# A four-layer graph network: the FFN's first product made turned, half a pair of tiles per step, and the transition reordered

## The diff under test

The first product is turned: blocks of W1 (128x128) are stationary, and the high and low parts of two tiles' att (256 columns) move, so that h1 comes out turned. A step makes half of a pair's h1 (two of four blocks of its features, 24 matmuls of 256 columns), for the tiles two steps ahead. ScalarE adds b1 as a per-partition bias within the ReLU (twice 256 columns) and makes the high part with a copy; VectorE makes the low part from SBUF. The bias addition on VectorE and h1's transposes go. The parts of att are loaded a pair at a time, in pieces of 512 B. In the transition, four first halves are run where two first products were, the loads are reordered, and the second half of the last tile of layer 1, the spreading of g3's rows and the split of W3 move into steps 2 and 3 of the pipeline.

```diff
-                def first_product(n, r):
-                    pe.wait_ge(attS_loaded[r % 2], twice(n, r))
-                    ge(pe, y_ready, n)
-                    product(nc, bank_b[:], attS[r % 2], (w_hi, w_lo), [(c, c) for c in range(KC)]
-                            ).then_inc(h1_done, 1)
-
-                def turn_h1(n):
-                    pe.wait_ge(h1_ready, n + 1)
-                    pe.wait_ge(att_kept, n + 1)
-                    for c in range(KC):
-                        ins = nc.tensor.transpose(turn_h[:, c, :], h1[:, c * P:(c + 1) * P], ident[:])
-                    ins.then_inc(h1T_done, 1)
+                def first_half(i, r, bank=hp[1]):
+                    first, _, b = halves(i, r)
+                    pe.wait_ge(attS_loaded[b], pair_loads(i, r))
+                    ge(pe, att_kept, i - 1)
+                    for s in range(2):
+                        f = slice((first + s) * P, (first + s + 1) * P)
+                        for c in range(KC):
+                            passes = split_passes(w_hi[:, c, f], w_lo[:, c, f],
+                                                  attS[b][0][:, c, :], attS[b][1][:, c, :])
+                            for q, (x, y) in enumerate(passes):
+                                ins = nc.tensor.matmul(bank[:, s * 2 * P:(s + 1) * 2 * P], x, y,
+                                                       start=c == 0 and q == 0, stop=c == KC - 1 and q == 2)
+                    ins.then_inc(h1_done, 1)
...
+                def h1_relu(i, r, bank=hp[1]):
+                    first, _, _ = halves(i, r)
+                    act.wait_ge(h1_done, i + 1)
+                    ge(act, h1T_lo_ready, i)
+                    for c in range(2):
+                        own = slice(c * 2 * P, (c + 1) * 2 * P)
+                        ins = nc.scalar.activation(h1[:, own], bank[:, own], ACT.Relu,
+                                                   bias=b1_col[:, first + c:first + c + 1])
+                    ins.then_inc(h1_ready, 1)
+
+                def h1_hi(i, r):
+                    _, own, b = halves(i, r)
+                    act.wait_ge(h1_ready, i + 1)
+                    ge(act, y_done, whole(i, r) - 2)
+                    nc.scalar.copy(h1T[b][0][:, own, :].rearrange("p c n -> p (c n)"), h1[:]
+                                   ).then_inc(h1T_hi_ready, 1)
...
-                    if live(n, 0):
-                        first_product(n, r)
+                    if live(n, -2) and not (isinstance(n, int) and n == 2):
+                        first_half(n + 2, r + 2)
...
+                    if isinstance(n, int) and n < 5:
+                        second_product(n, r, 0)
+                        second_product(n, r, 1)
+                    if isinstance(n, int) and n == 2:
+                        pe.wait_ge(att_ready, T - 1)
+                        out_sums(T - 1, 1)
+                    if isinstance(n, int) and n == 3:
+                        pe.wait_ge(att_ready, T)
+                        spread_rows(g3)
...
-                    if live(n, 0):
-                        turn_h1(n)
...
-                turn_att(0, 0)
                 pe.wait_ge(w_lo_parts, KC)
-                first_product(0, 0)
+                first_half(0, 0)
                 pe.wait_ge(at.summed, T)
                 ao_.pe_scores(nc, pe, 2 * m, same_graph)
-                turn_h1(0)
+                first_half(1, 1, hp[0])
+                turn_att(0, 0)
                 pe.wait_ge(at.turned_ready, 2 * T)
                 ao_.pe_turn(nc, pe, 2 * m, ident)
+                first_half(2, 2)
+                out_sums(2 * m, 0)
+                pe.wait_ge(ao_.turned_ready, 2 * (2 * m + 1))
+                ao_.pe_scores(nc, pe, 2 * m + 1, same_graph)
                 pe.wait_ge(w_lo_parts, 2 * KC)
-                second_product(0, 0)
-                second_product(0, 1)
-                out_sums(2 * m, 0)
-                ao_.pe_scores(nc, pe, 2 * m + 1, same_graph)
+                second_product(0, 0, 0)
+                second_product(0, 0, 1)
+                turn_att(1, 1)
+                first_half(3, 3)
```

More of the change, by code:

```diff
@@ L961, in gnn_stack_kernel @@
             w_hi = late("w_hi", [P, 4 * KC, D], F32R)
+            attS = [(late("att_hi0", [P, KC, 2 * P], F32R), late("att_lo0", [P, KC, 2 * P], F32R))]
             stage = [w_first, late("w_second", [P, KC, D])]
-            attS = [(late(f"att_hi{b}", [P, KC, P], F32R), late(f"att_lo{b}", [P, KC, P], F32R)) for b in range(2)]
             h1, att_n = late("h1", [P, D]), late("att_n", [P, D])
-            h1T = (late("h1T_hi", [P, KC, P], F32R), late("h1T_lo", [P, KC, P], F32R))
-            g3_terms, res, spare = late("g3_terms", [P, 2, D]), late("res", [P, D]), late("spare", [P, D])
+            h1T_hi0, g3_terms = late("h1T_hi0", [P, KC, 2 * P], F32R), late("g3_terms", [P, 2, D])
+            h1T = [(h1T_hi0, late("h1T_lo0", [P, KC, 2 * P], F32R))]
             w_lo = late("w_lo", [P, 4 * KC, D], F32R)
@@ L1006, in gnn_stack_kernel @@
             g3 = Gat("g3", 3 * KC, agg_3, small_3, wop[1], g3_own, 256, g3_rows, g3_terms, g3_agg, g3_z)
+            g2.wide, g3.wide = wop, (wop[1], shared)
             weights = (w1, w2, W2, W3)
@@ L1044, in by_head, with run3 @@
                 return bank.rearrange("p (h c n) -> p h c n", h=2, c=KC)
-            def run3(eng, step, ahead=0):
-                stop = T // R - (1 if ahead else 0)
+            def run3(eng, step, ahead=1):
+                stop = T // R - ahead
                 for n in range(2, 2 * R):
@@ L1068, in loads, with pair_loads, whole, halves @@
                 return 16 * (t // 2 + 1) if isinstance(t, int) else 8 * (t - r % 2) + 16
-            def twice(t, r):
-                return 32 * (t // 2 + 1) if isinstance(t, int) else 16 * (t - r % 2) + 32
+            def pair_loads(i, r):
+                return 64 * (i // 4 + 1) if isinstance(i, int) else 16 * (i - r % 4) + 64
+            def whole(i, r):
+                return i - r % 2
+            def halves(i, r):
+                first = 2 * (r % 2)
+                return first, slice(first, first + 2), (r // 2) % 2
             @block.sync
@@ L1097, in store, with store_natural @@
                     sp.dma_start(rows(att_lo_rows, s), who[j][:]).then_inc(att_lo_stored, 16)
+                def store(s, j):
+                    store_halves(s, j)
+                    store_natural(s)
+                def store_natural(s):
                     sp.wait_ge(att_b2_made, s + 1)
@@ L1120, in load_split @@
                     for part, source in ((0, att_hi_rows), (1, att_lo_rows)):
-                        sp.dma_start(attS[b][part][:].bitcast(F32).rearrange("p c n -> p (c n)"), rows(source, t)
-                                     ).then_inc(attS_loaded[b], 16)
+                        for j in range(2):
+                            sp.dma_start(attS[b][part][:, :, j * P:(j + 1) * P].bitcast(F32),
+                                         rows(source, t + j).rearrange("p (c n) -> p c n", c=KC)
+                                         ).then_inc(attS_loaded[b], 16)
                 def load_natural(t, b):
@@ L1139, in step3 @@
                         load_natural(n + 2, r % 2)
-                        sp.wait_ge(h1_done, n + 1)
-                        load_split(n + 2, r % 2)
+                        if r % 2 == 1 and live(n, -6):
+                            sp.wait_ge(h1_done, n + 3)
+                            load_split(n + 5, (r // 2 + 1) % 2)
                         sp.wait_ge(x1b_ready, n + 1)
                         load_x1(n + 2, r % 2)
+                    if isinstance(n, int) and n == 3:
+                        store(T - 1, 1)
+                    if isinstance(n, int) and n == 5:
+                        sp.wait_ge(att_hi_stored, 16 * T)
+                        sp.wait_ge(att_lo_stored, 16 * T)
+                        sp.wait_ge(att_stored, 16 * T)
                 m = PAIRS - 1
                 sp.wait_ge(wo_done, 8 * m + 2)
-                load_weights(1)
+                sp.wait_ge(att_hi_stored, 64)
+                sp.wait_ge(att_lo_stored, 64)
+                sp.wait_ge(att_stored, 32)
+                load_split(0, 0)
+                load_natural(0, 0)
                 sp.wait_ge(agg_done, 4 * PAIRS)
-                sp.dma_start(b1_row[:], b1.partition_broadcast(P)).then_inc(rows_loaded, 16)
                 sp.dma_start(gamma_row[:], gamma.partition_broadcast(P)).then_inc(rows_loaded, 16)
@@ L1152, in _ @@
                 sp.dma_start(beta_row[:], beta.partition_broadcast(P)).then_inc(rows_loaded, 16)
+                load_x1(0, 0)
                 sp.wait_ge(wo_done, 8 * m + 4)
[L1154 to L1161, removed]
+                load_weights(1)
+                store_halves(2 * m - 1, 1)
+                sp.wait_ge(wo_done, 8 * PAIRS)
+                load_split(2, 1)
+                store_natural(2 * m - 1)
+                load_natural(1, 1)
+                load_x1(1, 1)
```

(115 more changed lines are left out.)

119 lines of the change are left out of this document (59 added, 60 removed).

## The computation

```python
h = elu(gat_heads(x, adj, W_heads, a_heads))          # four heads
out = elu(gat_heads(h, adj, W_out, a_out))            # "att" in the kernel
ffn = maximum(out @ w1 + b1, 0.0) @ w2 + b2           # the change is in out @ w1
y = ffn + out
y = (y - mean(y)) / sqrt(var(y) + 1e-5) * gamma + beta
x = layernorm(x + y)
# layers 2 and 3, each:
Wh = x @ W
attn = softmax(where(adj == 0, -inf, leaky_relu(Wh @ a_src + (Wh @ a_dst).T)))
x = layernorm(x + attn @ Wh)
```

## The kernel as it stood

| | |
|---|---|
| median of three runs | 3152.46 us |
| profiled execution, its own time | 3149.78 us |
| its span | 3148.1 us |
| TensorE busy | 3090.6 us (98%) |
| VectorE busy | 2298.0 us (73%) |
| GpSimd busy | 2027.3 us (64%) |
| ScalarE busy | 1727.4 us (55%) |
| granted clock, whole span | 0.995 |

### Profiler output for the unedited kernel

The page is one execution under the profiler, slowest core; times in us unless marked ns, Lnnn a source line. Parts: engine busy times, 40 slices in busy tenths (PEclk is TensorE's granted clock), DMA queues, the critical chain, the costliest instruction groups (busy, mean ns, idle before and its releaser), DMA issues.

```text
span 3148.1 us, 63950 instructions
## 1 busy us (share of the span) xinstructions
PE 3090.6 (98%) x19081; PEld 2682.9 (85%) x19081; DVE 2298.0 (73%) x4889; ACT 1727.4 (55%) x4197; POOL 2027.3 (64%) x2773
## 2 busy tenths in 40 slices
PE   8999989999999999999999999998999999999998
PEld 6888878888888888898888988897788888888886
DVE  6777656777777776777777777765787878787876
ACT  3333335555555555555555555543566666666665
POOL 5666635565666666666666666542678787877775
PEclk9999999999999999999999999999999999999999
DMA  5555411111111111111111111113332222222220
GB/s 196 179 189 177 151 45 40 41 50 50 47 53 40 53 40 54 46 47 53 47 48 38 60 40 50 50 41 132 107 97 87 95 88 92 91 90 93 87 96 27
DMA packets 132224, 244.65 MB, mean 78 GB/s; under 512 B 15296, under 2 KB 15296, under 8 KB 132160
## 3 DMA queue, kind: packets, MB, share of 16 engines
q1 hardware_dynamic: 120384, 218.72, 20.5%
q10 hardware_dynamic: 9216, 16.78, 1.4%
q0 software_dynamic: 2560, 8.39, 0.8%
HBM read 159.94 MB, written 83.89 MB: 77 GB/s over the span
## 4 chain that ended last, share of the span: by engine, by line
PE 78%; issue 4%; POOL 3%; DVE 1%; ACT 1%; DMA 0%; SPq 0%; POOLq 0%; ACTq 0%; DVEq 0%
PE wop L1967 23%; PE hp L1953 20%; PE hp L47 11%; PE wop L47 10%; PE agg L1936 4%; PE shared L1975 2%; PE shared L2078 2%; PE agg L2078 2%; POOL w_first L1193 1%; PE shared L248 1%; PE hp L2105 1%; PE hp L2118 1%; PE smallp L200 1%; POOL g_terms L1261 0%; PE smallp L148 0%
## 5 line engine op out<-in xcount | busy, mean ns | idle before, releaser
L1193 POOL TENSOR_TENSOR w_first<-xd,v_row 128x512 f32<-128x512 f32 x480 | 682.8, 1436 | 341.4 <-DMA xd<-x_scratch 312.5
L1953 PE MATMUL hp<-yT_hi,big_hi 128*128 128x256 f32 x2048 | 595.1, 291 | 0.0
L1953 PE MATMUL hp<-yT_hi,big_lo 128*128 128x256 f32 x2048 | 580.0, 283 | 0.0
L1953 PE MATMUL hp<-yT_lo,big_hi 128*128 128x256 f32 x2048 | 579.7, 283 | 0.0
L1967 PE MATMUL wop<-big_hi,hT_hi 128*128 128x512 f32 x1024 | 424.6, 415 | 0.4 <-ACT v_row L1372 0.4
L1967 PE MATMUL wop<-big_hi,hT_lo 128*128 128x512 f32 x1024 | 402.1, 393 | 0.0
L1967 PE MATMUL wop<-big_lo,hT_hi 128*128 128x512 f32 x1024 | 400.5, 391 | 0.0
L1953 PEld LDWEIGHTS hp<-yT_hi,big_hi 128*128 128x128 f32 x2048 | 392.6, 192 | 7.5 <-DVE yT_lo L1644 0.7
L1953 PEld LDWEIGHTS hp<-yT_lo,big_hi 128*128 128x128 f32 x2048 | 392.5, 192 | 3.0 <-issue 0.2
L1953 PEld LDWEIGHTS hp<-yT_hi,big_lo 128*128 128x128 f32 x2048 | 392.5, 192 | 0.0
L1330 ACT ACTIVATE w_first<-w_first 128x512 f32<-128x512 f32 x480 | 301.6, 628 | 149.4 <-POOL w_first L1193 149.4
(11 more groups left out here) (217 smaller groups left out, 7843.9 us busy)
## 6 DMA issues: line engine op xcount, KB each, us to landing
x0f<-in_x_turned SPq DMA_DIRECT2D x64, 256.0 KB, 2.7
xt<-in_x SPq DMA_DIRECT2D x64, 256.0 KB, 2.9
x_scratch<-w_first ACTq DMA_DIRECT2D x64, 256.0 KB, 2.3
xa<-x_scratch SPq DMA_DIRECT2D x64, 256.0 KB, 2.7
att_hi_scratch<-att_hi SPq DMA_DIRECT2D x64, 256.0 KB, 2.0
att_lo_scratch<-who SPq DMA_DIRECT2D x64, 256.0 KB, 2.0
att_scratch<-attT SPq DMA_DIRECT2D x64, 256.0 KB, 2.0
att_hi<-att_hi_scratch SPq DMA_DIRECT2D x64, 256.0 KB, 2.8
```

The source lines that it names most:

```text
L1193: nc.gpsimd.tensor_tensor(terms[:, k % TR, :], xd[:], v_row[:, k, :], ALU.mult).then_inc(terms_ready, 1)
L1953: ins = nc.tensor.matmul(hp[half][:, s * 2 * P:(s + 1) * 2 * P], a, b, start=c == 0 and i == 0, stop=c == KC - 1 and i == 2)
```

## On the chip

The edit hardly moved the run time (-0.19%).

The changed kernel takes 3143.47 us (median of 16 runs, 3139.89 to 3146.29); the kernel before, run beside it, takes 3148.89 us (median of 16, 3144.88 to 3153.11). The ratio is 0.9981 with a 95% interval of 0.9973 to 0.9988: faster, but by 5.4 us where 24 were forecast, and a hair under the 0.2% that the forecast called likely. The profiled execution took 3139.89 us, its span is 3138.2 us.

The account below looks back on a forecast made before the run. TensorE's issue time was taken to bound the loop. Gains of 15 us (loop), 6 us (transition) and 3 us (last two tiles) summed to 24 us, giving 3129 us, range 3112 to 3144.

Parts of the forecast that it names:

- The loop: Steady steps: TensorE's issue time sets the pace; net gain 0.23 to 0.30 us a tile, 14 to 18 us over about 60.
- The four transposes: Steady loop: h1's transposes hold the next matmul back by 0.36 us; the change removes them.
- The new product: Steady loop: twenty-four 256-column matmuls, 2.88 us, replace twelve of 512, 2.82 us; 0.06 more, up to 0.13 with dearer entry.
- The transition: Between stage two and loop: two more tiles' first product fills 9 us of TensorE holes; 6 us gained, wide error.
- The rival, moved work: Theory B of the experiments, transition: two extra first-product halves cost their TensorE time; thinning them gains 5 to 6 us.
- The forecast's strongest counter-case: Transition: W2's and W3's splits, pushed back, bring low-clock waits costing some 30 us; kernel near 3160 us; slower: chance 0.04.
- The end: Last two tiles lose their first product, 2.8 us each; perhaps 2 us each gets through, 3 us in all.

## Looking back

### Why the forecast had the direction right and the size wrong

**The loop: right.** The forecast said that TensorE sets the pace of the steady step, and that dropping h1's four transposes less the dearer form of the product saves 0.23 to 0.30 us per tile. Measured: the step went from 14.36 to 14.10 us, 0.26, and 56 of them gave 14.5 us. With four more transposes per step put in, the step grew by 0.54 us and the kernel took 3172.18 us, so nothing else had become the limit.

**Inside that sum one term was too small.** The four transposes were priced at 0.36 us, the distance from their first start to the next product. In the kernel before, the attention transpose and these four held that product back by 0.47 us (2502.75 to 2503.22); without them it is 0.03 us (2504.02 to 2504.05), so they cost 0.44, or 0.11 each. The new product was priced at 0.06 to 0.13 us more: measured are 2.96 us for 24 matmuls of 256 columns against 2.85 us for 12 of 512, so 0.11. The second product is now cut in two by layer 3's attention transpose, which the forecast didn't count; from its start to the product after the transposes it takes 3.32 us, where it took 3.31, so that cost nothing. The remaining 0.06 us of the step lie in differences of 0.01 to 0.03 us, whose cause is open. Twice as many matmuls of half the width cost more because each has a fixed part: 256 columns are spaced 0.120 us apart and 512 columns 0.229, where halving would give 0.115. The Trainium skill, "TensorE: Matmul & The Clock Gate", section "Wait — 56ns, not 53.3ns?", describes such a fixed cost per matmul, about 2.5 ns on top of columns over 2.4 GHz. By that rule, as an estimate, 24 halves would cost 0.03 us more than 12 wholes. The two spacings here put about 11 ns on each matmul (twice 0.120 less 0.229), 0.13 us for twelve more of them, beside the measured 0.11: a fixed cost is there, as the rule says, but larger than its figure, and the measurement decides.

**The transition: wrong, and this is the step that failed.** The forecast took the transition's holes and low clock as room, and counted 6 us gained because two more tiles' first product would fill them. That gain had no source. These two first products are the ones that the last two steps no longer make, so what they give shows at the end, and there the forecast had counted it already; in holes they could at best cost nothing. And the transition did not stay as it was: it lost 9.0 us (95.74 to 104.78 us from stage two's last projection matmul to TensorE's fourth turn of layer 2's attention, which comes once per tile). That is 15 of the 17.6 us between the 24 that were forecast and the 6.4 that this pair of traces shows (5.4 by the medians). So the gain is small because the transition took back 9.0 of the 14.5 us that the loop gave. The largest single cause of that is W3's split, shown by a run: with W3's split alone left out of step 3 (layer 3 reads W2's halves instead, so TensorE's work is unchanged), the transition takes 100.51 us and the three steps at the loop's entrance 45.02 instead of 49.46 us. So 4.3 of the 9.0 us are this one block. The median of the kernel fell by 3.2 us with it, within overlapping intervals; but the one step that held the split took 19.4 to 20.1 us in three kernels with it and 14.0 to 15.9 in four without. The split puts 4.34 us on VectorE ahead of y; y frees `att_n` for ScalarE; ScalarE frees the PSUM bank that att's transposes now share with the first product; and only then may TensorE start the next 24 matmuls. These took 4.97 instead of 2.93 us at a clock that had fallen (0.57 granted from 2242.8 to 2247.7 us), but the split is not the reason: without it they were hardly faster (4.45 against 4.80 us from start to start). The same four subtractions had taken 2.50 us in the kernel before; now two of them run beside GpSimd's products and take 1.37 and 1.75 us. Taking out also layer 3's rows and the last tile of layer 1 gave 2.2 us more (100.51 to 98.31), in two steps of about 1 us, which is less than two profiles of nearly the same work can differ by: with att's transposes doubled, which takes nothing out, the transition took 102.01 us.

**The rival, moved work, is small.** The two extra halves of the first product in the transition are 5.8 us of TensorE time (48 matmuls at 0.12) and could have been most of the loss. With 44 of their 48 matmuls left out (5.3 us) the transition came down by 1.0 us (the median by 2.3), and by 1.2 us when the work moved into steps 2 and 3 had been cut first. Most of the work fell into holes. So the forecast was right that there was room, but filling a hole shortens nothing by itself.

**The forecast's strongest counter-case named the cause.** It said that late splits of W2 and W3 would bring new waits at the low clock, some 30 us. The transition grew by 9 us, W3's split being the largest part. Its 30 us had no working and were three times too much, it gave the chance of a slower kernel as 0.04, and nothing of it entered the sum, although W3's split stands in the pipeline's steps after the change.

**The end: right in kind, a third of the size.** Forecast 3 us from the last two tiles, which no longer make a first product; measured 1.0. The forecast's own terms don't add up here: it let 2 us of each tile through, which would be 4. The two steps shrank from 14.36 to 12.88 and 13.01 us, but the next two grew from 12.11 and 10.85 to 12.99 and 11.11. The chain of waits runs through GpSimd there in both kernels. Pieces of the chain of the kernel before (start us, us, what), and then of the kernel after:

```profile
3068.34 1.08 issue
3069.42 0.88 POOL g_terms L1261
3070.67 0.75 POOL g_own L1267
```

```profile
3083.73 1.31 POOL g_terms L1291
3086.06 1.17 issue
3087.23 0.91 POOL g_terms L1291
3088.14 0.79 issue
3089.45 0.55 POOL cols L389
```

In the window 3060 to 3075 of the kernel after GpSimd is busy 13.47 of 15 us. That its slower products cost the rest there is argued from the trace; no run tested it.

**What stays open.** Of the 9.0 us lost, 4.3 are W3's split; the other 4.7 are not divided by any run beyond the spread of the profiles. With all the moved pieces cut and the extra halves thinned, the transition takes 97.07 us against 95.74, about where it was. The longer splits beside GpSimd's products (W2's four subtractions 5.55 us instead of 2.50, W3's 4.34), the reordered loads, the order of the hand-written part and the PSUM bank shared by first product and transposes were not tried alone. A better place for W3's split was not tried either.

### What to carry to other kernels

A saving on the engine that is full in a loop can be priced from start-to-start distances in the trace, and here it came through (0.26 us a step, 0.23 to 0.30 forecast). The stretches around the loop need another sum: follow what each engine's list now holds ahead of the operation that the full engine waits for. Holes in TensorE's time are not time to be won: here they took in 5.3 us of extra work for about 1 us and gave nothing back. Work moved from one place to another saves once, where it is gone, and must not be counted a second time where it is put. A block moved "into the loop, where there is room" has the price of what it delays: here 4.3 us of VectorE time ahead of one small operation made the transition 4.3 us longer. And an operation moved beside other work can itself grow, as these four subtractions did, from 2.50 to 4.34 us.

### What the runs showed of the hardware

- A 128x128 fp32 transpose costs 0.11 us of TensorE's issue. Four more in a group put the next product off by 0.44 us. A single one between products puts the next start off by only 0.02 to 0.03 us, but the product after that comes 0.31 to 0.32 us later instead of 0.23, which makes 0.11 as well.
- VectorE's low part of h1 reads two operands from SBUF now, where one came from PSUM. Its own time hardly changed (696 against 692 ns), but GpSimd's products, some of which run at the same time, went from 1293 to 1458 ns on average, and a 64-column operation on VectorE from 225 to 519 ns (mean from 2300 to 3000 us; half of them still take 226 or less). The GpSimd timeline of the kernel after has two products, of which the first is stretched to 1.81 us, where VectorE's operation, second, falls on it; the other takes 1.29:

```profile
2519.61 3.07 POOL L1291 TENSOR_TENSOR g_terms<-x,g_v_row 128x512 f32<-128x512 f32 x2
```

```profile
2519.58 0.69 DVE L1888 TENSOR_TENSOR h1T_lo<-h,h1T_hi 128x512 fp32r<-128x512 f32 x1 [1.10 <-ACT h1T_hi L1586]
```

  Two such products take 2.55 us in the kernel before. The Trainium skill, "SBUF — State Buffer", section "Who interferes with whom", says that a VectorE instruction with two SBUF inputs contends with a GpSimd instruction that reads SBUF. This case's trace agrees: 3.07 against 2.55 us. It cost nothing in the loop, which TensorE sets. In the transition the stretched operations are VectorE's own subtractions of W2 and W3 (up to 1.79 us each instead of 0.69), and they stand in the chain that ended last.
- The granted clock fell in windows with holes: 0.77 in the 15 us windows from 2177, 2207 and 2237 us of the kernel after, in which TensorE is busy 11.20, 9.23 and 9.94 us, and 1.00 from 2222 us, where it is busy 13.19.
